# Three attentions: the softmax maximum as a bias of 128-column exponentials, in place of a subtraction over 1024 columns

### Which function is being tuned?

```python
scores = jnp.einsum('bnhd,bmd->bhnm', q, k) * scale
scores = jnp.where(causal[None, None], -jnp.inf, scores)
weights = jax.nn.softmax(scores, axis=-1)
attn = jnp.einsum('bhnm,bmd->bnhd', weights, v).reshape(b, n, D_MODEL)
return attn @ w_o
```

### Which lines change?

DVE no longer subtracts. It still finds the maxima, and turns the 128x8 tile of them into a bias, the maximum times minus the scale (with the floor of layer 0 in the same instruction). ACT reads the scores from PSUM, one exponential for each group of 128 columns, because a bias has one value in each partition; eight make a half. `e0` loses its factor, since the tile already has it.

```diff
             def exponentiate(b, half):
                 act.wait_ge(S["less_ready"], 2 * M(b) + half + 1)
-                cols = exps[:, half * 8 * P:(half + 1) * 8 * P]
-                act.activation(cols, cols, ACT.Exp, scale=SCALE).then_inc(S["ex_ready"], 1)
+                wait(act, S["t_done"], 2 * M(b))
+                for i in range(8 * half, 8 * half + 8):
+                    ins = act.activation(exps[:, i * P:(i + 1) * P], ps[:, i // 4, i % 4 * P:(i % 4 + 1) * P], ACT.Exp,
+                                         bias=nm[:, b % 2, i:i + 1], scale=SCALE)
+                ins.then_inc(S["ex_ready"], 1)
...
-                                       nm[:, s, :].rearrange("q (g t p) -> q g t p", t=2, g=4), ACT.Exp, scale=-SCALE)\
+                                       nm[:, s, :].rearrange("q (g t p) -> q g t p", t=2, g=4), ACT.Exp)\
...
                         if a == 0:
-                            dve.tensor_scalar(most, most, floor[:, :], None, ALU.max).then_inc(S["nm_ready"], 1)
-                            dve.wait_ge(S["nm_ready"], 2 * b + half + 1)
-                        dve.tensor_tensor(exps[:, half * 8 * P:(half + 1) * 8 * P].rearrange("p (i n) -> p i n", n=P),
-                                          scores, bc(most, P, 2), ALU.subtract).then_inc(S["less_ready"], 1)
+                            dve.tensor_scalar(most, most, floor[:, :], -SCALE, ALU.max, ALU.mult).then_inc(S["less_ready"], 1)
+                        else:
+                            dve.tensor_scalar(most, most, -SCALE, None, ALU.mult).then_inc(S["less_ready"], 1)
```

### Where does the old version spend its time?

One profiled execution on the slowest core, in us unless ns is written; L12 is line 12 of the kernel. 1 busy time (PEld: TensorE's weight loads), 2 busy tenths in 40 slices (PEclk: granted clock), 3 DMA queues, 4 the chain that ended last, 5 costly groups with the idle time before them and its releaser, 6 DMA issues.

```text
span 799.0 us, 16051 instructions; the slowest of 8 cores (782.2 to 799.0 us)
## 1 busy us (share of the span) xinstructions
PE 651.6 (82%) x6466; PEld 462.7 (58%) x6474; DVE 420.5 (53%) x981; ACT 275.8 (35%) x517; POOL 200.4 (25%) x307
## 2 busy tenths in 40 slices
PE   2999986999996899889999866799985895665665
PEld 2787763577774476777877544677763542222223
DVE  2579876558786410566777568456674141111112
ACT  1254451235552313354545211346652231111110
POOL 2001112311773302243334123011002432111111
PEclk9699997569998799999999979899997698557677
DMA  8940000000011000000000059000001999999981
GB/s 254 328 163 1 2 1 0 1 1 2 1 37 71 1 0 1 1 2 2 3 2 3 3 177 328 23 2 1 2 2 62 283 319 352 348 346 344 349 304 58
DMA packets 11608, 83.47 MB, mean 104 GB/s; under 512 B 3328, under 2 KB 4608, under 8 KB 6784
## 3 DMA queue, kind: packets, MB, share of 16 engines
q1 hardware_dynamic: 7952, 80.88, 30.2%
q0 software_dynamic: 2560, 1.06, 0.5%
q10 hardware_dynamic: 1024, 0.53, 0.2%
HBM read 79.82 MB, written 1.05 MB: 101 GB/s over the span
## 4 chain that ended last, share of the span: by engine, by line
PE 48%; DMA 17%; issue 15%; DVE 10%; ACT 7%; POOL 3%; SPq 1%; another core or an unknown queue 0%; DVEq 0%; POOLq 0%; ACTq 0%
DMA weights_early<-in_experts 9%; DMA expert_slot<-in_experts 6%; PE ps L628 4%; PE ps L592 4%; PE ps L1498 4%; PE ps L932 4%; PE ps L1509 3%; PE ps L636 3%; PE ps L960 2%; PE ps L624 2%; ACT wide L1053 2%; PE ps L878 2%; PE ps L1730 2%; PE ps L1711 2%; PE ps L646 2%
## 5 line engine op out<-in xcount | busy, mean ns | idle before, releaser
L288 POOL TENSOR_TENSOR veps<-mv,const 128x1 f32<-128x1 f32 x64 | 15.1, 236 | 326.0 <-DVE mv L283 325.1
L798 DVE TENSOR_REDUCE nm<-ps 128x8 f32<-128x1024 f32 x48 | 58.5, 1220 | 30.1 <-PE ps L628 29.7
L1812 DVE COPY o_part<-ps 128x256 f32<-128x256 f32 x32 | 13.6, 424 | 115.4 <-PE ps L1730 115.4
L628 PEld LDWEIGHTS ps<-kT,qm 32*128 32x128 f32 x768 | 50.1, 199 | 21.8 <-issue 21.8
L1679 POOL DMA_DIRECT2D o_all<-o_part x64 | 32.1, 506 | 122.2 <-DVE o_part L1812 122.2
L628 PE MATMUL ps<-kT,qm 32*128 32x128 f32 x768 | 59.8, 297 | 0.0
L803 DVE TENSOR_TENSOR probs<-ps,nm 128x1024 f32<-128x1024 f32 x48 | 58.8, 1224 | 1.7
L636 PE MATMUL ps<-const,probs 128*128 128x128 f32 x384 | 52.8, 284 | 3.8 <-ACT probs L721 3.7
L721 ACT ACTIVATE probs<-probs 128x1024 f32<-128x1024 f32 x48 | 49.6, 1057 | 15.2 <-DVE probs L803 15.2
L636 PEld LDWEIGHTS ps<-const,probs 128*128 128x128 f32 x384 | 45.9, 147 | 7.7 <-ACT probs L721 6.1
L772 ACT COPY probs<-ps 128x1024 f32<-128x1024 f32 x48 | 47.5, 1029 | 6.3 <-PE ps L636 5.8
(11 more groups left out here) (253 smaller groups left out, 1412.1 us busy)
## 6 DMA issues: line engine op xcount, KB each, us to landing
weights_early<-in_experts SPq DMA_DIRECT2D x12, 2048.0 KB, 28.1
expert_slot<-in_experts SPq DMA_DIRECT2D x8, 2048.0 KB, 40.4
wide<-in_experts SPq DMA_DIRECT2D x3, 2048.0 KB, 33.7
weights_mid<-in_experts SPq DMA_DIRECT2D x3, 2048.0 KB, 36.8
after_slot<-in_experts SPq DMA_DIRECT2D x3, 2048.0 KB, 40.6
groups_slot<-in_experts SPq DMA_DIRECT2D x3, 2048.0 KB, 44.3
weights_early<-in_weights SPq DMA_DIRECT2D x1, 2377.5 KB, 28.4
weights_early<-in_weights SPq DMA_DIRECT2D x1, 2180.0 KB, 20.4
```

Source lines behind the costliest of these rows:

```text
L628: last = pe.matmul(ps[:, g, j * P:(j + 1) * P], qm[rows, s, j % 2, j // 2, :], kT[rows, s, j // 2 % KEY_TILES[a], :], start=False, stop=Tr ...
L798: dve.tensor_reduce(most, scores, AX.X, ALU.max).then_inc(S["max_done"], 1)
```

### What were the times without the change?

| | |
|---|---|
| time, median of 3 runs | 801.65 us (799.58 to 801.65) |
| profiled execution, its own time | 800.78 us |
| its span on the slowest core (core 2) | 799.0 us |
| spans of the eight cores | 782.2 to 799.0 us |
| mean granted TensorE clock of core 2 | 0.869 |
| PE busy / DVE busy / ACT busy | 651.6 (82%) / 420.5 (53%) / 275.8 us (35%) |
| chain that ended last, by engine | PE 48%, DMA 17%, issue 15%, DVE 10%, ACT 7% |

### What did the forecast say?

PE and a chain through ScalarE were taken to close each 11.18 us round together; 48 us more minus 15 us of waits gave 33, taken as 30 because some end blocks lose less: 832 us, range 820 to 844.

### Faster or slower?

New time over old: 1.0676, so slower.

The kernel became slower by more than was forecast: 854.7 us (853.05 to 856.82, four runs) against 800.71 us, a ratio of 1.0676 with a 95% interval of 1.0621 to 1.073. All eight cores are longer, 841.1 to 851.4 us against 782.2 to 799.0 us. On the page after, VectorE is busy for 383.4 us instead of 420.5 and ScalarE for 328.0 instead of 275.8.

A forecast was written before the change was run, and what follows sets the result against it.

The forecast's parts named there:

- The direction: The whole kernel: slower by over 0.3%, chance 0.95; within 0.3%, chance 0.02.
- the first mechanism: ScalarE's work between headT and probsT in plain attentions, without slack: sixteen small exponentials add 2.0 us a block, 48 us.
- idle for a third of the round: ScalarE in a plain attention's 11.18 us round: idle time lies later, before the next xcT and headT, ended only by PE.
- the step that failed: VectorE's side: ScalarE's 15.2 us of waits for the subtraction go; the subtractions' remaining time counts for nothing.
- What comes back: ScalarE's wait for VectorE's subtraction, in first blocks and blocks with VectorE side work: 15.2 us in all.
- upward risk of PE's waits: PE's new waits might cost granted clock; no size of its own, it widens the range upward.
- The other side: ScalarE's exponentials: sixteen overlap into the old 2 us, 15 us of waits go, kernel near 787 us; faster, chance 0.03.

### Why was the prediction wrong?

The forecast was 832 us (820 to 844); the kernel took 854.7 us. The kernel lost 54 us: some 34 because sixteen small exponentials replaced two wide ones on a chain without slack, and 20 because a small new VectorE instruction was held up by GpSimd in one stage. The direction and the first mechanism were forecast; the second cost was missing from the sum.

**Main cause, part one: ScalarE's chain, some 34 us.** Sixteen biased exponentials replaced two wide ones on the chain from `headT` to the first copy to `probsT`, which had no slack. The prediction priced this at 2.0 us a block, from the 0.25 us between the starts of biased activations, 48 us in 24 blocks. It took off 15 us, ScalarE's waits for the subtraction, and rounded 33 down to 30. That was right: with the product that makes the bias taken out of stage 2, so that little but the chain is left, ScalarE's waits for VectorE before the exponentials were 0.0 us and the kernel took 834.6 us, 34 us above before. With two wide exponentials in place of the sixteen, still read from PSUM, it took 797.3 us; the three attention stages lost 50 us, close to the 48 that the prediction had put for that step, and another 6 us went between them, more than the exponentials there explain. A round of stage 6 went from 11.18 to 13.41 us; 0.13 us of it is the first copy behind the small exponentials, which was not foreseen. The prediction also said that ScalarE is idle for a third of the round; by its rows it is 4.6 of 11.18 us, two fifths, which changes nothing in the sum.

**Main cause, part two: products held by GpSimd in stage 2, 20 us.** This is the step that failed. The prediction took all of ScalarE's waits for VectorE as gone and saw on VectorE only what leaves; the 128x8 product that the change adds there (the maxima times minus the scale, the bias of the exponentials) never entered the sum. In stage 2 five of these products took 3.4 to 3.95 us instead of 0.17, each until a GpSimd addition of 128x2048 on the weights of layer 1 (4.5 us) ended. ScalarE and PE waited behind them, PE up to 4.07 us; the granted clock of such a block was 0.80, and it lasted 17 us instead of 12. With the product taken out of stage 2 the kernel took 834.6 instead of 854.7 us. With GpSimd's additions cut to 16 columns instead, the sixteen products around that stage fell from 20.3 to 2.7 us, and its 17 us blocks vanished.

The Trainium skill says it on its page "SBUF — State Buffer", section "Who interferes with whom": a tensor_scalar can, depending on its operands, take a port pair that VectorE shares with GpSimd, whoever issues first keeps it for the whole instruction, and a reduction does not contend. The trace agrees: each product began behind a GpSimd addition and ended within 0.03 us of its end, while a reduction beside one took its usual 1.23 us. That it is a port is the page's word; the runs show only who waits for whom. Such a row could have been read beforehand. Timeline of the kernel before, stage 2, core 2:

```profile
221.74 4.57 POOL L484 TENSOR_TENSOR wide<-wide,weights_early 128x2048 f32<-128x2048 f32 x1
...
224.41 1.23 DVE L803 TENSOR_TENSOR probs<-ps,nm 128x1024 f32<-128x1024 f32 x1
...
226.39 4.55 POOL L486 TENSOR_TENSOR weights_early<-wide,weights_early 128x2048 f32<-128x2048 f32 x1
...
229.19 1.90 DVE L298 TENSOR_SCALAR xn<-x_all,mv,rstd 128x256 f32<-128x256 f32 x1
```

The old subtraction, with the scores read from PSUM, took its usual 1.23 us inside one addition. The scaling `xn`, from SBUF to SBUF and 0.41 us in the median of its 48, took 1.90 us, until 231.09, just behind the end of the next addition (230.94). Beside the six long additions on core 2, before and after, only VectorE instructions that read SBUF alone stretched (`xn` and the product); all that read PSUM kept their usual time. The change swapped an instruction that reads PSUM for one that reads SBUF alone and put it on the chain.

**What comes back.** The prediction took ScalarE's 15.2 us of waits for the subtraction as gained. Outside the holds that is borne out block by block: rounds of stage 0 went from 11.5 to 13.73 us where ScalarE had not waited for VectorE before, and only from 12.77 to 13.73 where VectorE's side work had made ScalarE wait. In stage 2 the waits came back behind the product, 10.5 us.

**Granted clock.** The prediction named it as an upward risk of PE's waits. It fell, and lowest behind the held products: with the product taken out of stage 2, blocks there with PE waits of 0.90 and 0.75 us ran at 1.00, and one at 0.87 lasted 13.54 instead of 11.95 us; with GpSimd's additions short, three blocks on core 2 were at 0.87. How the 20 us divide between the hold itself and the lowered clock behind it was not separated.

**The other side.** The forecast's way to a gain, small exponentials that overlap so that sixteen take the old 2 us, did not come about: they follow each other every 0.25 us, and sixteen take 4.24 us.

### What carries over to other kernels?

Price every instruction that a change adds, on the engine that it relieves too: a 0.17 us product cost 20 us because it was held until long GpSimd additions beside it ended, and the whole chain waited for it. Ahead of moving work, look in the trace for an instruction of the same kind, with operands in the same memories, next to GpSimd's long ones and see whether it stretches. And count small activations by their distance in the trace: 0.25 us each with a bias operand made sixteen cost twice two wide ones, on an engine that was idle for two fifths of the round but not there.

### What did the hardware show that was not expected?

- The bias operand costs more than the smallness: 128-column exponentials follow each other every 0.25 us with it and every 0.16 us without it, so its share is 0.09 us each. The Trainium skill gives about 93 ns for each such operand ("ScalarE: Activation LUTs", section "What ACT_TABLE_LOAD costs"); these runs agree.
- Behind the sixteen small exponentials the copy to `probsT` took 1,141 ns on average instead of 1,029, with the same shape; with two wide exponentials in their place, read from PSUM too, it took 1,042 ns. Why is not shown.
- Where the maximum was left out of the exponent, the stretch between stages 2 and 6, with the exponentials of one block in it, was 5 to 6 us shorter at a higher granted clock (262.0 us at 0.96 with two wide exponentials, 262.9 at 0.95 with sixteen, 268.0 at 0.94 in the changed kernel). Whether the other values in the data are the reason was not tested.
- In the kernel with the product taken out of stage 2, three of four blocks with the same work ran at a granted clock of 1.00 and one at 0.87. What decides which block dips stays open.
